# A deeper split-ahead in a lattice of convolutions, and a spline basis written as a minimum

### Which function is being tuned?

```python
# lattice: 4 columns x 4 rows of cells, each conv3x3 + bias + relu, outputs split in 3
for col in range(4):
    for row in range(4):
        if col == 0:
            ins = [input_tensor] if row == 0 else [outs[row - 1][-1]]
        elif row == 0:
            ins = [outs[row][0], outs[row + 1][1]]
        elif row == 3:
            ins = [outs[row][0], outs[row - 1][-1]]
        else:
            ins = [outs[row][0], outs[row + 1][1], outs[row - 1][-1]]
        outs[row] = _cell(W[col, row], b[col, row], ins)
...
# spline block, per pixel and input channel
out = einsum(silu(patches), base_weight.sum) + einsum(b_splines(patches), (spline_weight * scaler).sum) + bias
...
x = x + lattice(gn(x)); x = x + circular(gn(x)); x = x + spline(gn(x)); x = x + conv(gn(x))
```

### What does the change do?

Splits run two pieces ahead of TensorE where they ran one image ahead. Cells with two outputs store an image by two DMAs and not four, for which the order of their output rows and taps is transposed. Taps are turned earlier from cell 9 on and spread over 5 steps in place of 7. The spline basis, with a the distance to the knot and v = max(2 - a, 0), is min(v^2 v, (4 - 3 a^2) v): ScalarE gives 3a^2 and v^2, VectorE three operations. Before it was v^3 - 4w^3 with w = max(v, 1) - 1. The features live at other places of F, and the first `hats` and the norms of images 5 to 7 are put among the last circular convolutions.

```diff
-        self.stores = 0 if outs[0][1] is None else 1 if self.m == 3 else 4
+        self.stores = 0 if outs[0][1] is None else {3: 1, 2: 2, 1: 4}[self.m]
...
-    TURN_STEPS = {(k, 2): f"cell{k + 2}" for k in range(NC - 2)}
-    TURN_STEPS.update({(5, 5): "circular", (9, 5): "conv", (10, 5): "kan"})
+    TURN_STEPS = {(k, 2): f"cell{k + 2}" for k in range(9)}
+    TURN_STEPS.update({(9, 0): "cell11", (9, 3): "cell12", (10, 2): "cell13", (11, 2): "cell14", (12, 2): "cell15"})
+    TURN_STEPS.update({(5, 5): "circular", (9, 6): "conv", (10, 5): "kan"})
+    RAW_STEPS = {(k, 4): k + 3 for k in range(9)}
+    RAW_STEPS.update({(8, 6): 12, (9, 4): 13, (10, 0): 14, (10, 6): 15})
...
             elif cell.m == 2:
-                for r in range(2):
-                    first = target_row(k, b, 0, r)
-                    for s2 in range(2):
-                        rows = (2 * r + s2) * HALO
-                        yield (LAT[first:first + HALO, s2 * SEG:(s2 + 1) * SEG],
-                               st[rows:rows + HALO, 1 - s2:1 - s2 + SEG])
+                first = target_row(k, b, 0, 0)
+                for s2 in range(2):
+                    yield (LAT[first:first + 4 * C, s2 * SEG:(s2 + 1) * SEG],
+                           st[s2 * 4 * C:(s2 + 1) * 4 * C, 1 - s2:1 - s2 + SEG])
...
-                if k + 1 < NC:
-                    spread_cell(k + 1, b, 7)
-                for name, at in (("circular", 5 * B + 6), ("conv", 9 * B + 6)):
+                if k + 1 < NC and k != 12:
+                    spread_cell(k + 1, b, 5)
+                if k == 11:
+                    spread_cell(13, b, 8)
+                for name, at in (("circular", 5 * B + 6), ("conv", 9 * B + 7)):
                     if at <= s < at + 3:
                         spread_single(name, s - at)
+                if k == 11 and b == 6:
+                    pool.wait_ge(kan_ready, 2)
+                    for r in range(2):
+                        last = pool.memset(KS[:, r * TS:(r + 1) * TS], 0.0)
+                    last.then_inc(ns_clear, 1)
...
-            split_hi(0, 0)
+            for i in range(2):
+                split_hi(piece_step(i), i - pieces_before[piece_step(i)])
             for s in range(STEPS):
                 k, b = divmod(s, B)
                 cell = cells[k]
-                if s + 1 < STEPS:
-                    split_hi(s + 1, 0)
-
                 if s >= SLOTS_S and (s - SLOTS_S) // B < NC - 1:
                     z = s - SLOTS_S
                     act.wait_ge(image_stored[z % B], 16 * stores_before[z // B + 1])
                 elif s >= SLOTS_S:
                     act.wait_ge(added[0], (s - SLOTS_S) % B + 1)
-                half = (cell.chunks + 1) // 2
-                evacuate(s, range(half))
-                if s + 1 < STEPS and cells[(s + 1) // B].pieces == 2:
-                    split_hi(s + 1, 1)
-                evacuate(s, range(half, cell.chunks))
+                part = cell.chunks // cell.pieces
+                for h in range(cell.pieces):
+                    ahead = pieces_before[s] + h + 2
+                    if ahead < TOTP:
+                        split_hi(piece_step(ahead), ahead - pieces_before[piece_step(ahead)])
+                    evacuate(s, range(h * part, (h + 1) * part))
                 if (k, b) in TURN_STEPS:
                     turned_hi_part(TURN_STEPS[k, b])
                 if k == NC - 1 and b >= 2:
                     l1_rows(b - 2)
             l1_rows(B - 2)
-            l1_rows(B - 1)
...
-                if n >= 2:
-                    act.wait_ge(kan_v3, n - 1)
+                if n:
+                    act.wait_ge(kan_a2, n)
                 for j in range(GROUP):
                     t = g * GROUP + j % 2 * 2 + j // 2
-                    last = act.activation(UA[n % 2][:, j * TS:(j + 1) * TS], NS[b % 2], ACT.Abs, scale=2.5,
-                                          bias=CB[:, t:t + 1])
+                    last = act.activation(AA[:, j * TS:(j + 1) * TS], NS[b % 2], ACT.Abs, scale=2.5, bias=CB[:, t:t + 1])
                 last.then_inc(kan_u, 1)
                 act.wait_ge(kan_u, n + 1)
-                act.activation(UA[n % 2], UA[n % 2], ACT.Relu, scale=-1.0, bias=TWOS[:, 0:1])\
-                   .then_inc(kan_v, 1)
+                if n >= 2:
+                    act.wait_ge(feat_ready, n - 1)
+                act.activation(VV[n % 2], AA, ACT.Relu, scale=-1.0, bias=TWOS[:, 0:1]).then_inc(kan_v, 1)
+                if n == 0:
+                    act.wait_ge(added[0], B)
+                act.activation(A2[n % 2], AA, ACT.Square, scale=3.0 ** 0.5).then_inc(kan_a2, 1)
                 act.wait_ge(kan_v, n + 1)
-
                 if n >= 2:
                     act.wait_ge(feat_lo, n - 1)
-                act.activation(U2[n % 2], UA[n % 2], ACT.Square).then_inc(kan_v2, 1)
+                act.activation(U2[n % 2], VV[n % 2], ACT.Square).then_inc(kan_v2, 1)
...
-            act.wait_ge(added[0], B)
             kan_image(0)
             hats(0)
-            act.wait_ge(l1_done, B)
+            l1_rows(B - 1)
             for n in range(ROUNDS):
                 b, g = divmod(n, KAN_SETS)
-                act.wait_ge(kan_w, n + 1)
-
-                if n:
-                    act.wait_ge(feat_ready, n)
-                act.activation(W2SQ, WW, ACT.Square).then_inc(kan_w2, 1)
                 if n:
                     feature_hi(n - 1)
                 if g == 0:
...
                     if b:
                         act.wait_ge(tile_used, used(b - 1, "silu"))
                         act.wait_ge(halo_rows[KAN_SETS], b * 64)
-                    act.activation(FQ[:, BASES, 0], SILU, ACT.Copy).then_inc(silu_hi, 1)
-                    if b == 3:
-                        act.wait_ge(edge_done, 1)
-                    if b >= 3:
-                        l3_rows(b - 3)
+                    act.activation(FR[:, 2, 0, 0], SILU, ACT.Copy).then_inc(silu_hi, 1)
+                    if b + 1 < B:
+                        kan_image(b + 1)
                 if n + 1 < ROUNDS:
-                    if g == 1:
-                        kan_image(b + 1)
                     hats(n + 1)
+                if g == 0 and b == 3:
+                    act.wait_ge(edge_done, 2)
+                if g == 0 and b >= 3:
+                    l3_rows(b - 3)
...
             split_lo(0)
+            split_lo(1)
             for s in range(STEPS):
                 k, b = divmod(s, B)
-                if s + 1 < STEPS:
-                    split_lo(s + 1)
+                for ahead in range(pieces_before[s] + 2, min(pieces_before[s + 1] + 2, TOTP)):
+                    split_lo(ahead)
...
+            def inner(n):
+
+                dve.wait_ge(kan_v, n + 1)
+                dve.wait_ge(kan_a2, n + 1)
+                nc.vector.scalar_tensor_tensor(A2[n % 2], A2[n % 2], -1.0, VV[n % 2], ALU.mult, ALU.mult)\
+                    .then_inc(near, 1)
+
+            def outer(n):
+
+                dve.wait_ge(kan_v2, n + 1)
+                nc.vector.tensor_tensor(U2[n % 2], U2[n % 2], VV[n % 2], ALU.mult).then_inc(far, 1)
+
+            def basis(n):
+
+                dve.wait_ge(near, n + 1)
+                dve.wait_ge(far, n + 1)
+                nc.vector.scalar_tensor_tensor(U2[n % 2], A2[n % 2], 4.0, U2[n % 2], ALU.add, ALU.min)\
+                    .then_inc(feat_ready, 1)
+
+            def silu(b):
+
+                dve.wait_ge(tanh_ready, b + 1)
+                nc.vector.scalar_tensor_tensor(SILU, SILU, 1.0, NS[b % 2], ALU.add, ALU.mult).then_inc(silu_ready, 1)
+
+            def silu_low(b):
+
+                dve.wait_ge(silu_hi, b + 1)
+                nc.vector.tensor_tensor(FR[:, 2, 0, 1], SILU, FR[:, 2, 0, 0].bitcast(F32), ALU.subtract)\
+                    .then_inc(silu_lo, 1)
+
+            tail(0, B - 1)
+            l1_split_lo(B - 2)
+            l1_update(4)
+            tail(1, 3)
+            inner(0)
+            l1_split_lo(B - 1)
+            outer(0)
+            l1_update(5)
+            basis(0)
+            tail(1, 4)
+            silu(0)
+            for n in range(1, ROUNDS):
                 b, g = divmod(n, KAN_SETS)
-                v, w, v2, w2 = UA[n % 2], WW, U2[n % 2], W2SQ
-                dve.wait_ge(kan_v, n + 1)
-                nc.vector.tensor_scalar(w, v, 1.0, 1.0, ALU.max, ALU.subtract).then_inc(kan_w, 1)
-                dve.wait_ge(kan_v2, n + 1)
-                nc.vector.tensor_tensor(v2, v2, v, ALU.mult).then_inc(kan_v3, 1)
-                if n == 0:
-                    tail(1, B - 1)
-                if g == 0 and b >= 3:
-                    tail(2, b - 3)
-                dve.wait_ge(kan_w2, n + 1)
-                dve.wait_ge(kan_w, n + 1)
-                nc.vector.scalar_tensor_tensor(w2, w2, 4.0, w, ALU.mult, ALU.mult).then_inc(kan_w3, 1)
-                if n:
-                    feature_lo(n - 1)
-                if g == 1 and b >= 2:
-                    update(b - 2)
+                inner(n)
+                outer(n)
```

(108 more changed lines are left out.)

90 lines of the change are left out of this document (51 added, 39 removed).

### What did one profiled run look like?

How to read it: one execution, slowest core, us unless ns; L and a number is a source line. 1 busy time by engine, 2 the same in 40 slices (tenths; PEclk the granted TensorE clock), 3 DMA queues, 4 the chain that set the end, 5 groups by cost and what they waited for, 6 DMA issues and landing times.

```text
span 1440.4 us, 15065 instructions
## 1 busy us (share of the span) xinstructions
PE 1218.7 (85%) x5088; PEld 896.5 (62%) x5088; DVE 786.8 (55%) x962; ACT 710.4 (49%) x740; POOL 562.4 (39%) x901
## 2 busy tenths in 40 slices
PE   1377787989999999989999999899977459778876
PEld 0255555766666677756666777677766347556654
DVE  5467665147556522255556522345545597778843
ACT  2465564345445434444544534323344599777811
POOL 5763237554640225611321237955653410221102
PEclk9998898999999999999999999999989769888887
DMA  8587668699999967799988878966752144555653
GB/s 89 161 226 200 180 192 254 157 217 208 215 185 200 216 171 213 195 188 174 214 200 182 204 190 228 248 177 190 173 90 59 25 64 72 87 83 88 96 87 50
DMA packets 108624, 232.14 MB, mean 161 GB/s; under 512 B 42804, under 2 KB 56708, under 8 KB 100356
## 3 DMA queue, kind: packets, MB, share of 16 engines
q1 hardware_dynamic: 73888, 131.34, 46.2%
q0 software_dynamic: 34112, 99.58, 25.8%
q10 hardware_dynamic: 548, 0.27, 0.2%
HBM read 122.05 MB, written 85.75 MB: 144 GB/s over the span
## 4 chain that ended last, share of the span: by engine, by line
PE 74%; DVE 6%; issue 5%; DMA 4%; POOL 4%; ACT 3%; SPq 3%; DVEq 0%; ACTq 0%; POOLq 0%
PE PB L1612 59%; PE PB L1584 13%; ACT F L1075 2%; SPq L745 1%; DVE S L1488 1%; PE PB L1575 1%; DVE F L1470 1%; DMA S<-lattice 1%; SPq L773 1%; POOL lattice L981 1%; DMA S<-in_x 1%; POOL taps L828 1%; POOL lattice L931 1%; DVE F L1389 1%; DMA F<-F 1%
## 5 line engine op out<-in xcount | busy, mean ns | idle before, releaser
L1612 PE MATMUL PB<-F,WA 128*96 128x512 f32 (+1 forms) x3792 | 940.9, 410 | 83.2 <-DVE F L1389 39.3
L1612 PEld LDWEIGHTS PB<-F,WA 128*96 128x96 f32 (+1 forms) x3792 | 674.2, 179 | 340.8 <-issue 70.4
L1086 ACT ACTIVATE S<-PB,BIAS 96x512 f32<-96x512 f32 (+1 forms) x320 | 217.4, 686 | 465.9 <-PE PB L1612 460.6
L981 POOL DMA_DIRECT2D lattice<-S x336 | 174.7, 538 | 553.0 <-ACT S L1086 534.3
L1075 ACT ACTIVATE F<-S 128x2116 fp32r<-128x2116 f32 (+4 forms) x160 | 260.9, 1631 | 97.4 <-DMA S<-lattice 97.4
L1377 DVE TENSOR_TENSOR F<-S,F 128x1089 fp32r<-128x1089 f32 (+2 forms) x80 | 121.5, 1519 | 242.8 <-ACT F L1075 242.3
L1584 PE MATMUL PB<-F,WA 128*128 128x512 f32 x576 | 162.8, 446 | 48.3 <-DVE F L1470 48.3
L1389 DVE CAST F<-F 64x528 fp32r<-64x528 f32 (+4 forms) x304 | 185.0, 658 | 3.5
L1379 DVE TENSOR_TENSOR F<-S,F 128x1058 fp32r<-128x1058 f32 x64 | 80.7, 1261 | 173.9 <-ACT F L1075 173.5
L1584 PEld LDWEIGHTS PB<-F,WA 128*128 128x128 f32 x576 | 123.3, 217 | 84.2 <-issue 52.1
L803 POOL TENSOR_TENSOR RS<-VE,NHALF 128x1 f32<-128x1 f32 (+1 forms) x25 | 31.0, 1240 | 210.2 <-DVE VE L1302 210.2
(11 more groups left out here) (124 smaller groups left out, 824.1 us busy)
## 6 DMA issues: line engine op xcount, KB each, us to landing
lattice<-S POOLq DMA_DIRECT2D x48, 817.5 KB, 6.1
S<-lattice SPq DMA_DIRECT2D x448, 66.1 KB, 5.2
lattice<-S POOLq DMA_DIRECT2D x192, 136.2 KB, 3.5
S<-lattice SPq DMA_DIRECT2D x160, 136.1 KB, 3.0
S<-lattice SPq DMA_DIRECT2D x72, 272.5 KB, 5.0
S<-lattice SPq DMA_DIRECT2D x160, 70.1 KB, 3.0
S<-lattice SPq DMA_DIRECT2D x80, 136.2 KB, 5.3
S<-lattice SPq DMA_DIRECT2D x160, 66.0 KB, 3.1
```

The costliest lines, as they stand in the source:

```text
L981: pool.dma_start(dst, src).then_inc(image_stored[b], 16)
L1086: act.activation(wide(to[:, at:at + TS])[:, :, 0:RX], pixels(RING_BANK[n % SLOTS_O][0:cell.rows, :]), ACT.Relu, bias=BIAS[0:cell.rows, k:k ...
L1612: last = nc.tensor.matmul(bank, WA[0:rows, first:first + cell.rows], wide(FP[0:rows, i % SLOTS_F, part, at:at + TS])[:, :, 0:RX], start=j ...
```

### What were the times without the change?

| | before |
|---|---|
| time, median of 3 (lowest to highest) | 1437.92 us (1434.1 to 1438.53) |
| the profiled execution's own time | 1442.49 us |
| its span | 1440.4 us |
| TensorE matmul (PE) busy | 1218.7 us, 85% |
| TensorE weight load (PEld) busy | 896.5 us, 62% |
| VectorE (DVE) busy | 786.8 us, 55% |
| ScalarE (ACT) busy | 710.4 us, 49% |
| GpSimd (POOL) busy | 562.4 us, 39% |
| mean granted TensorE clock | 0.931 |
| DMA moved | 232.14 MB, 108624 packets |

### What was predicted before the run?

TensorE, 85% busy, was taken as nearest to a bound, with only its idle time to remove. The terms 25 + 7 + 20 + 13 = 65 us came off 1437.9, giving 1373 us, range 1335 to 1410.

### What happened to the run time?

Run time went down by 6.1%.

| | before | after |
|---|---|---|
| time, median of 4 (lowest to highest) | 1438.22 us (1434.1 to 1441.6) | 1350.4 us (1347.84 to 1358.18) |
| span of the profiled execution | 1440.4 us | 1356.4 us |
| matmul busy | 1218.7 us | 1188.7 us |
| mean granted TensorE clock | 0.931 | 0.955 |

The ratio of after to before is 0.939, with a 95% interval of 0.9356 to 0.9425: 88 us less. The forecast was 1373 us with a range of 1335 to 1410. The profiled execution of the changed kernel was its slowest (1358.18 us; the others took 1347.84 to 1351.97), so differences of spans between traces can be some us off those of the medians.

What follows compares the result with a forecast made beforehand.

Steps and rivals of the forecast that it cites:

- the early cells: One-input cells, 70 to 250 us: splitting a second piece ahead hides copy, subtraction and broadcasts behind matmuls; 25 of 40 idle us.
- the taps: Cell 13: turning taps early removes most of TensorE's one 7.8 us wait for them; 7 us.
- the junction with the spline block: From 1120 to 1180 us: computing the first features beside the last convolutions hides about 20 us.
- the spline rounds: Steady rounds, no engine full: VectorE loses the 1.26 us clamp, the square stops waiting for VectorE; 0.8 us each, 13 us.
- Other cells: Cells with two pieces an image: the order stays nearly the same, so nothing is gained there.
- The strongest way named for a slower end: ScalarE awaits images two pieces ahead before evacuating; late loads delay stores and loads in 128 steps: 1455 us; slower 0.06.

### Why was the prediction right, and where its sum was not?

The forecast was 65 us less, 1373 us; measured were 88 us less, 1350.4 us. The direction and the range held, but the terms did not. By the traces, from the start of the program to the last cell the kernel gained 71.7 us where 32 were forecast (25 for the early cells, 7 for the taps); the junction with the spline block lost 8 us where 20 of gain were forecast; the spline rounds gained 22 us where 13 were forecast. Errors of about 40 and 9 us on one side and 28 on the other partly cancelled, so it was in part luck that the time lay in the range.

**Main cause.** The largest part of the gain, half of the net 88 us, is the split two pieces ahead. With that alone set back to one image the kernel took 1394.68 us against 1350.4 us, 44.3 us more, and this is a net number: cells 0 to 14 took 61.6 us longer and the last cell 17.6 us less. The second part is the early taps: with the old steps the kernel took 1371.09 us, 20.7 us more, of which 15.8 us stand in its trace as two waits of TensorE on taps. The two overlap, since with the split set back the lattice up to its last cell was still 10.1 us shorter than before the change (1037.6 against 1047.7 us). The third part is the spline rounds. By the traces the time up to the last cell fell by 71.7 us (1047.7 to 976.0 us), and all behind it by 12.3 us (392.7 to 380.4 us).

**Early cells: 25 us forecast, 41 us from the split.** The forecast said that with a second image split ahead, the copy, the subtraction and the broadcasts fall behind the matmuls of the image between. That mechanism was right: in the one-input cells with three outputs (cells 1 and 2) ScalarE's copy for an image stood behind its evacuations of the image two before, so it began only when TensorE began the image between. That image is 5 to 6 us of matmuls, while the copy (2.0 us), VectorE's subtraction (2.4) and broadcasts (2.6) take 7.0 us, and two images with 11.2 us of matmuls took 14.3 us. With the split alone set back, cells 0 to 4 took 234.5 us in place of 193.5. One row was misread on the way: of the 39.3 us that TensorE waited for the low part of a split, 20.8 are the start of the program, and only 4.6 and 3.2 us lie in cells 1 and 2. The other gaps there end with the copy (11.4 us) or with nothing that the profile shows (8.8 us).

The size failed in two ways. First, the forecast took only 25 of 40 idle us, so that the DMA engines would stay at a share of 0.9; the trace shows 0.94 and 0.95 in cells 1 and 2, at 254 and 275 GB/s against 205 and 184 before. Second, it counted idle time alone. The granted clock was 0.83 and 0.86 in these cells before, where TensorE stood still for 3 us or so in every 14, and 0.96 and 1.00 after. Over cells 0 to 4 the clocks of the rows put about 51 of 240.8 us at the lower of the two levels (1.2 GHz, a share of 0.5) before, and about 4 of 193.5 us after. The matmuls of these cells took 198.6 us and then 181.6 us, so 17 us came from the clock. (The Trainium skill, in TensorE: Matmul & The Clock Gate, under What's actually happening, says that the throttled state is the default and that activity releases it, at 1.2 or 2.4 GHz; this trace agrees, as the mean of a stretch rose as its gaps went.) The fullest engine of cells 1 and 2 is now VectorE, busy for 45.9 of 48.4 and 42.6 of 43.1 us.

**Other cells: no gain forecast from the split.** The forecast named the cells whose images are two pieces (5, 6, 9 and 10). Inside them it was right: cells 6 and 10 stayed within 1 us, as did the cells 7, 8 and 11 with one piece and two inputs. But the entries count: with the split one image ahead cells 5 and 9 took about 4 and 7 us longer. And cells 13 and 14, with three inputs and one output, took 9.0 us longer; these the forecast left out.

**Taps: 7 us forecast, 20.7 us measured.** The forecast read the one wait of 7.8 us at cell 13 from a kernel whose early cells were slow. Once they were fast, the old steps made TensorE wait 7.4 us for the taps of cell 4 as well, where it had waited 3.35 us. Two stores for two-output cells in place of four made no difference (1350.67 us with four against 1350.4 us).

**Junction: 20 us forecast as a gain, 8 us lost.** From the first circular convolution to the first broadcast halo matmul of the spline block it took 123.5 us before (1074.8 to 1198.3) and 131.7 us after (1002.3 to 1134.0). The forecast counted on the first features being computed beside the last convolutions. The step that failed is that this mixing was taken as free of the split's new depth. In the last cell SyncE issues the halo copies of a circular image ahead of the loads of a lattice image, ScalarE waits for that load to split two images ahead, and only then evacuates the present one, on which the next halo copies depend. That loop takes 17 us a turn, and the last cell went from 66.3 to 84.0 us. With the halo copies moved one step behind the loads, the kernel took 1334.91 us, 15.5 us less, the cell took 66.6 us, and the same stretch 111.9 us (1001.8 to 1113.7), 11.6 us less than before the change. So without the loop the new junction is about half as good as forecast, and the loop took more than all of it. Features, norms and their order were changed together there, and no run separates them.

The strongest way named for a slower end was this very mechanism, ScalarE held by a late load before it evacuates, but put on all 128 steps. ScalarE did wait for loads 34 times in the changed kernel, 164.0 us in all; yet from cell 5 to cell 14 TensorE stood still for only 2.7 us in waits, and from there on only the three waits of the last cell, 34.0 us, show up as gaps of TensorE. (The Trainium skill, in TensorE: Matmul & The Clock Gate, under Architectural detail: the array is 16× 32×32, not 1× 128×128, says that the queues of ScalarE and VectorE are strictly first in, first out. The trace agrees: an evacuation of 0.7 us stood behind the split for 9 to 12 us though its matmuls were done.)

**Steady spline rounds: 13 us forecast, about 22 us measured, and the named cause not found there.** From the first to the last broadcast halo matmul it took 214.1 us before and 192.4 us after. The forecast gave the gain to the clamp that VectorE no longer does, 0.8 us a round. That is the step that failed: with an operation of that size put back that changes no value, the steady images still came 30.7 us apart. The whole kernel took 9.7 us more, of which 3.6 us lie in the junction and 2.7 us in the first two images. In the kernel before, the images with block 3 beside them came 31.7 to 33.7 us apart. The chain ran there from the low part of the features over SyncE's issue of the halo copies of the spline (L773) and of block 3 (L759) and a transfer to TensorE, and the clamp is not on it:

```profile
1257.18 2.36 DVE S L1488
1259.54 2.28 DVE F L1470
...
1263.74 1.04 SPq L773
...
1268.89 0.59 SPq L759
1269.53 3.08 DMA WA<-WA
1272.74 17.46 PE PB L1584 x66
```

After the change the halo copies of block 3 stand between those of the two groups, and the chain holds only TensorE and two operations:

```profile
1202.81 25.47 PE PB L1617 x96
...
1228.91 1.96 ACT F L1198
...
1230.89 2.37 DVE F L1474
```

With these copies set back behind both groups the kernel took 1402.34 us, with SyncE in the chain again. That shows that the new rounds need this place in the queue. It does not measure what the old rounds lost by it: ScalarE's order differs, and the images then came 41 us apart, not 33. Of the 22 us, 7.9 us are shorter matmul busy time for the same matmuls (172.35 to 164.50 us, at a granted clock of 0.87 and 0.90); what share of the rest the queue and the order on ScalarE have each, no run here separates.

### What carries over to other kernels?

When work is fetched or prepared further ahead, go through every queue that holds the new wait and ask what stands behind it: a gain of 62 us in fifteen cells came with a loss of 17.6 us in the one cell where the load stood behind copies that needed the work behind the load. Price idle gaps of TensorE with the clock beside them: here 30 us of gaps brought 17 us of faster matmuls. A wait that is small in the kernel before can grow once what came ahead of it is faster, so a term read from it can be too low: 7.8 us here, where 20.7 were measured.

### What was not expected of the hardware?

The DMA engines carried 275 GB/s at a share of 0.95 in cell 2, against 184 GB/s at 0.67 before, and TensorE lost only 3 us to waits in it; a share above 0.9 was no wall here. And 96 DMAs fewer on GpSimd, at 0.54 us of issue each, changed the time by less than can be measured.
